# A last mixture on rows that carry their own norm, and a gated add shared by three engines

### What is the reference?

```python
x = x + L0_xcond(ln(x), ctx, ...)      # attention, 16 heads
x = x + L0_ffn(ln(x), ...)             # attention in two classes of tokens
x = x + L1_xcond(ln(x), ctx, ...)      # attention
x = x + L1_ffn(ln(x), Wg, We, be)      # the one-expert layer
x = x + L2_xcond(ctx, ln(x), ...)      # attention in a window
x = x + L2_ffn(ln(x), ...)             # first mixture: best of 8 experts, and a shared one
x = x + L3_xcond(ln(x), ctx, ...)      # attention ("attention 3")
x = x + L3_ffn(ln(x), ...)             # last mixture
```

```python
def L1_ffn(h, Wg, We, be):
    probs = softmax(h @ Wg)
    best = argmax(probs)                          # each expert takes cap tokens, in order
    mask = one_hot(best); gate = sum(probs * mask)
    mask = mask * (cumsum(mask) - 1 < cap)        # the rest get nothing
    return gate * kept * (h @ We + be)            # as the kernel computes it

def L3_ffn(x, Wr, br, W1, b1, W2, b2):
    expert = argmax(x @ Wr.T + br)                # 8 experts
    h = relu(x @ W1[expert].T + b1[expert])       # 128 -> 512
    return h @ W2[expert].T + b2[expert]          # 512 -> 128
```

### Which lines change?

**Rows.** X becomes a part of `x_rows`: each row has 131 numbers, the 128 of x, the token's number (moved up so that a spare row reads as a place out of bounds), and the row's two norm numbers, rstd and -mean * rstd. The last mixture scatters these rows, unnormalised. The router's weights are centred once (in the first mixture), so that the raw rows can be multiplied by them, and the logits are scaled by rstd where they are kept. Normalised rows in ACT are gone. An expert step now normalises its tile on DVE behind the load, and adds the output bias to the raw rows; the output add takes this sum. So each finished row is x + y and is scattered straight to the output; the rows without a token are out of bounds and are dropped. The pair work starts at unit 3, the groups are of 12, 8, 4, 4 and 4 tiles, and one of them is left behind the loop.

**One-expert layer.** ACT makes the root first, gates only every second chunk of four tiles, POOL adds those, and DVE does the other chunks' gating and adding in one operation. The next norm is made in two halves. The four evacuations for the next layer come between the gatings.

The rows and the tables:

```diff
-        X = sb("X", [128, TILES, D])
+        x_rows = sb("x_rows", [128, TILES, D + 3])
+        X = x_rows[:, :, 0:D]
+        row_rstd, row_nmr = x_rows[:, :, D + 1], x_rows[:, :, D + 2]
...
-        GROUP_TILES = [[(8 * q, 8) for q in range(GROUPS)], [(0, 8), (8, 12), (20, 4), (24, 4), (28, 4)]]
+        GROUP_TILES = [[(8 * q, 8) for q in range(GROUPS)], [(0, 12), (12, 8), (20, 4), (24, 4), (28, 4)]]
...
-        KEEP_AT, BEST_AT, RANK_AT = {8: 0, 14: 1, 16: 2}, {9: 0, 15: 1, 17: 2}, {10: 0, 16: 1}
-        PAIR_AT, PAIRS = 5, 13
+        KEEP_AT, BEST_AT, RANK_AT = {8: 0, 12: 1, 14: 2, 16: 3}, {9: 0, 13: 1, 15: 2, 17: 3}, {10: 0, 14: 1, 16: 2}
+        PAIR_AT, PAIRS = 3, 15
```

SP, the last mixture:

```diff
+                if m == 1:
+                    return
                 ys_rows = ys_dram[SLOTS * 128:, :].rearrange("(t p) d -> p t d", p=128)
```

POOL:

```diff
-                    if l == 3 and u in (12, 13, 14):
-                        scatter(1, 0, 3 * (u - 12), min(3 * (u - 12) + 3, 8))
+                    if l == 3 and u >= 12:
+                        scatter(1, 0, 3 * (u - 12), 3 * (u - 12) + 3)
...
+            def mixture1():
+                pool.wait_ge(x_updated, TILES * 3)
+                for c in range(0, CHUNKS, 2):
+                    xc = X[:, c * TPC:c * TPC + TPC, :]
+                    pool.wait_ge(y_gated, TPC * (c // 2 + 1))
+                    pool.tensor_tensor(xc, Yt[:, c * CHUNK:c * CHUNK + CHUNK].rearrange("p (t d) -> p t d", d=D), xc,
+                                       ALU.add).then_inc(y_added, 1)
...
+                    if m == 0:
+                        pool.indirect_dma_start(ys_dram[:, :], row, y, None).then_inc(rows_out[i], 16)
+                    else:
+                        pool.indirect_dma_start(out_rows, row, y, None, bounds_check=TOK - 1,
+                                                oob_is_err=False).then_inc(rows_out[i], 16)
```

DVE, in `keep_logits`:

```diff
-                v.tensor_tensor(part(1, 0, q), psT[:, at:at + NE * n].rearrange("p (t e) -> p e t", e=NE),
-                                rb[:, :].unsqueeze(2).broadcast_to([128, NE, n]), ALU.add).then_inc(logits_kept, 1)
+                v.wait_ge(group_norm, (first + n) // 2)
+                lg = part(1, 0, q)
+                v.tensor_tensor(lg, psT[:, at:at + NE * n].rearrange("p (t e) -> p e t", e=NE),
+                                row_rstd[:, first:first + n].unsqueeze(1).broadcast_to([128, NE, n]), ALU.mult).then_inc(logits_kept, 1)
+                v.wait_ge(logits_kept, 2 * q + 1)
+                v.tensor_tensor(lg, lg, rb[:, :].unsqueeze(2).broadcast_to([128, NE, n]), ALU.add).then_inc(logits_kept, 1)
```

DVE, the one-expert layer:

```diff
+                def add_gated(t):
+                    ins = v.scalar_tensor_tensor(X[:, t, :], Yt[:, t * D:t * D + D], gate[:, 1, t:t + 1], X[:, t, :], ALU.mult, ALU.add)
...
+                pairs = CHUNKS // 2
+                for i in range(pairs + 1):
+                    if i < pairs:
+                        for t in range((2 * i + 1) * TPC, (2 * i + 2) * TPC - 1):
+                            add_gated(t)
+                    if i > 0:
+                        for t in range(8 * i - 8, 8 * i):
+                            tile_stats(4, t)
+                    if i == 2:
+                        finish_first = norms_of(4, slice(0, TILES // 2), 0)
+                    if i < pairs:
+                        v.wait_ge(y_added, i + 1)
+                        add_gated((2 * i + 2) * TPC - 1)
+                    if i == pairs - 1:
+                        finish_first()
```

DVE, an expert step of the last mixture:

```diff
+                def normalise_tile(k):
+                    x = rows_at(k)
+                    v.wait_ge(tile_loaded[k % 4], loads(1, k))
+                    wait_reuse(v, e_turned, before + k - 1)
+                    v.tensor_scalar(tile_xn[k % 2], x[:, 0:D], x[:, D + 1:D + 2], x[:, D + 2:D + 3], ALU.mult, ALU.add).then_inc(e_scaled, 1)
...
+                    if m == 1 and live(0):
+                        if k + 1 < tiles:
+                            normalise_tile(k + 1)
+                        v.wait_ge(e_scaled, before + k + 1)
+                        x = rows_at(k)[:, 0:D]
+                        v.tensor_tensor(x, x, b2_all[:, bass.ds(expert(j) * D, D)], ALU.add).then_inc(e_res, 1)
...
                         v.tensor_tensor(ys[b // 4 % 2][:, 128 * c:128 * c + 128], psO[b % 2][:, 0:128],
-                                        b2_all[:, bass.ds(expert(b) * D, D)], ALU.add).then_inc(e_y, 1)
+                                        rows_at(b)[:, 0:D], ALU.add).then_inc(e_y, 1)
```

ACT, the one-expert layer:

```diff
-                for c in range(4):
+                rstds(3)
+                for c in range(2):
                     take_a(c)
-                rstds(3)
...
-                for k in range(CHUNKS):
+                for k in range(0, CHUNKS, 2):
                     for t in range(k * TPC, k * TPC + TPC):
                         row = Yt[:, t * D:t * D + D]
                         act.activation(row, row, ACT.Copy, scale=gate[:, 1, t:t + 1]).then_inc(y_gated, 1)
-                    if k < 4:
-                        take_z(4 + k)
+                    take_z(k)
+                    take_z(k + 1)
+                root_of(4, slice(0, TILES // 2), 0)
```

PE, attention 3:

```diff
                 def turn_pair(p):
-                    pe.wait_ge(row_norm, 2 * p + 2)
                     for t in range(2):
-                        mm = pe.transpose(psY[:, 128 * t:128 * t + 128], rows_of_x[1][:, 2 * p + t, 0:D], ident)
+                        mm = pe.transpose(psY[:, 128 * t:128 * t + 128], X[:, 2 * p + t, :], ident)
```

More of the change, by code:

```diff
@@ L214, in build @@
         sc2 = [work[1][:, CHUNK * i:CHUNK * i + CHUNK] for i in range(2)]
-        xl = [work[1][:, 2 * CHUNK + TPC * (D + 2) * i:2 * CHUNK + TPC * (D + 2) * (i + 1)] for i in range(2)]
+        xl = [work[1][:, 2 * CHUNK + TPC * (D + 3) * i:2 * CHUNK + TPC * (D + 3) * (i + 1)] for i in range(2)]
         th = [xl[i][:, 0:CHUNK] for i in range(2)]
@@ L257, in build @@
         ys = xts
+        by_tile = lambda x: x.rearrange("p (t d) -> p t d", d=D)
         by_row = lambda x, m: x[:, 0:TPC * ROW[m]].rearrange("p (t d) -> p t d", d=ROW[m])
         to_row = [sb(f"to_row{i}", [128, TPC], U32) for i in range(2)]
+        tile_xn = [xn[0][:, i, :] for i in range(2)]
         xT = [Pr[i][:, 0:128] for i in range(2)]
@@ L1091, in last_groups @@
             def last_groups():
-                v.wait_ge(group_norm, 16)
-                for t in range(30, TILES):
-                    v.tensor_scalar(rows_of_x[1][:, t, 0:D], X[:, t, :], rstd[:, t:t + 1], nmr[:, t:t + 1],
-                                    ALU.mult, ALU.add).then_inc(row_norm_v, 1)
-                for q in (3, 4):
-                    keep_logits(q)
-                    best_of(1, q)
-                    rank_of(1, q, rank_at(q))
-                    place(1, q)
+                keep_logits(4)
+                best_of(1, 4)
+                rank_of(1, 4, rank_at(4))
+                place(1, 4)
             def dispatch():
@@ L1445, in expert_step @@
                         wait_reuse(v, rows_out[i], outs_ahead(m, k))
[L1446 to L1447 removed]
+                        numbers = by_row(xl[i], m)[:, 0:j + 1, D]
+                        if m == 0:
+                            v.tensor_tensor(to_row[i][:, 0:j + 1], numbers, spare_row[:, k - j:k + 1], ALU.max).then_inc(row_nos, 1)
+                        else:
+                            v.tensor_scalar(to_row[i][:, 0:j + 1], numbers, float(NOWHERE), None, ALU.add).then_inc(row_nos, 1)
                     if live(0):
@@ L1577, in four_roots @@
                     act.activation(lnw[:, 5, ts], lnw[:, 4, ts], ACT.Exp, scale=-0.5).then_inc(group_root, 1)
-                def normalise_rows(first, last):
-                    act.wait_ge(group_norm, 2 * (first // 4) + 2)
-                    for t in range(first, last):
-                        act.activation(rows_of_x[1][:, t, 0:D], X[:, t, :], ACT.Identity, bias=nmr[:, t:t + 1],
-                                       scale=rstd[:, t:t + 1]).then_inc(row_norm, 1)
                 def turned(u):
@@ L2245, in expert_step @@
                     if live(0):
-                        if m == 0:
-                            pe.wait_ge(e_scaled, k + 1)
-                        else:
-                            pe.wait_ge(tile_loaded[k % 4], loads(m, k))
+                        x = by_row(xl[k // 4 % 2], 0)[:, j, 0:D] if m == 0 else tile_xn[s]
+                        pe.wait_ge(e_scaled, before + k + 1)
                         wait_reuse(pe, e_xT, before + k - 1)
-                        pe.transpose((psT, psY)[s][:, 0:128], by_row(xl[k // 4 % 2], m)[:, j, 0:D], ident).then_inc(e_turned, 1)
+                        pe.transpose((psT, psY)[s][:, 0:128], x, ident).then_inc(e_turned, 1)
                     if live(1):
```

219 lines of the change are left out of this document (107 added, 112 removed).

### What did one profiled run look like?

One profiled execution on the slowest core, in us unless ns is written; L12 is line 12 of the kernel. 1 busy time (PEld: TensorE's weight loads), 2 busy tenths in 40 slices (PEclk: granted clock), 3 DMA queues, 4 the chain that ended last, 5 costly groups with the idle time before them and its releaser, 6 DMA issues. The chain is left out here.

```text
span 1097.7 us, 32356 instructions
## 1 busy us (share of the span) xinstructions
PE 938.4 (85%) x12720; PEld 709.1 (65%) x12720; DVE 754.9 (69%) x1651; ACT 596.6 (54%) x1231; POOL 377.3 (34%) x415
## 2 busy tenths in 40 slices
PE   4689998988889998999976689999978999976993
PEld 2457775455666764677754566679835777755992
DVE  4678786646888857888857676657487888761443
ACT  2656565653556654666646675246654676612561
POOL 5033320425333211333200003846723326064442
PEclk8899999989999999999999799999989999967996
DMA  8499980000000000000020001123310112111225
GB/s 248 134 334 322 290 208 3 1 7 5 2 2 3 3 2 1 2 2 3 3 92 1 1 3 57 45 62 91 99 34 17 35 32 68 50 37 54 71 72 170
DMA packets 82013, 73.12 MB, mean 67 GB/s; under 512 B 7600, under 2 KB 77168, under 8 KB 81872
## 3 DMA queue, kind: packets, MB, share of 16 engines
q1 hardware_dynamic: 76656, 61.49, 20.2%
q0 software_dynamic: 4544, 9.36, 2.5%
q10 hardware_dynamic: 672, 0.27, 0.1%
HBM read 24.42 MB, written 46.46 MB: 65 GB/s over the span
## 5 line engine op out<-in xcount | busy, mean ns | idle before, releaser
L1591 ACT ACTIVATE P_t<-ps_pt 128x512 f32<-128x512 f32 x256 | 146.0, 596 | 137.3 <-PE ps_pt L1914 132.3
L1928 PE MATMUL psT<-VB,P_t 128*64 128x18 f32 x4096 | 165.9, 214 | 26.9 <-ACT P_t L1591 19.9
L1928 PEld LDWEIGHTS psT<-VB,P_t 128*64 128x64 f32 x4096 | 140.4, 137 | 66.0 <-ACT P_t L1591 48.6
L956 DVE TENSOR_REDUCE mx<-ps_sc 128x16 f32<-128x1024 f32 x128 | 150.1, 1215 | 16.7 <-PE ps_sc L1902 16.6
L1914 PE MATMUL ps_pt<-cst,work 128*128 128x128 f32 x1024 | 151.5, 281 | 0.0
L967 DVE TENSOR_TENSOR work<-ps_sc,mx 128x1024 f32<-128x1024 f32 x128 | 150.2, 1215 | 0.0
L1554 ACT ACTIVATE work<-work 128x1024 f32<-128x1024 f32 x128 | 128.2, 1048 | 34.3 <-DVE work L967 34.0
L1914 PEld LDWEIGHTS ps_pt<-cst,work 128*128 128x128 f32 x1024 | 112.2, 142 | 5.5 <-ACT work L1554 1.5
L640 POOL TENSOR_TENSOR kbh<-KT,cst 128x512 f32<-128x512 f32 x64 | 65.2, 1039 | 140.2 <-PE ps_sc L1902 107.0
L640 POOL TENSOR_TENSOR rt<-KT,cst 128x512 f32<-128x512 f32 x64 | 65.5, 1044 | 117.5 <-PE ps_sc L1902 117.4
L763 POOL DMA_INDIRECT ys_dram<-work,to_row x78 | 76.4, 979 | 73.0 <-DVE to_row L1446 38.5
(11 more groups left out here) (333 smaller groups left out, 1658.4 us busy)
## 6 DMA issues: line engine op xcount, KB each, us to landing
xs_dram<-slots SPq DMA_DIRECT2D x1, 17160.0 KB, 57.7
xs_dram<-slots SPq DMA_DIRECT2D x1, 17028.0 KB, 123.0
QT<-ys_dram SPq DMA_DIRECT2D x8, 512.0 KB, 6.1
work<-xs_dram SPq DMA_DIRECT2D x39, 65.0 KB, 1.9
work<-xs_dram SPq DMA_DIRECT2D x39, 64.5 KB, 1.9
VB<-L_ffn_W1b_in SPq DMA_DIRECT2D x8, 258.0 KB, 2.6
ctxT<-ctxT_in SPq DMA_DIRECT2D x4, 512.0 KB, 6.9
X<-x_in SPq DMA_DIRECT2D x4, 512.0 KB, 8.0
```

What stands on the lines that cost most here:

```text
L956: v.tensor_reduce(mx4[:, :, HPR * t:HPR * t + HPR], sc[:, :, HPR * t:HPR * t + HPR], AX.X, ALU.max).then_inc(max_ready, 1)
L1591: act.activation(P_t[:, 512 * c:512 * c + 512], ps_pt[:, 512 * (c % 2):512 * (c % 2) + 512], ACT.Copy).then_inc(p_evac, 1)
L1928: mm = pe.matmul(psT[64 * b:64 * b + 64, 144 * t + 18 * g:144 * t + 18 * g + 18], P_t[:, at:at + 64], VB[:, UNIT * u + 2 * t + b, g, :, :] ...
```

### How long did it take before?

| | |
|---|---|
| median of 3 runs | 1104.2 us (1101.93 to 1104.84) |
| the profiled execution | 1099.49 us, its span 1097.7 us |
| busy, of the span | PE 85%, DVE 69%, PEld 65%, ACT 54%, POOL 34% |
| mean granted clock of PE | 0.949 |
| one-expert layer, 556.0 to 613.6 | PE 34.14 busy, DVE 40.19, ACT 31.91, POOL 0.24 |
| last part, 1079.5 to 1097.7 | PE 0, DVE 5.20, POOL 0.96; DMA share 0.84 |

### Faster or slower?

Faster: a run takes 3.3% less time than it did.

The changed kernel took 1066.3 us (median of 4, 1059.1 to 1074.3) against 1103.4: a ratio of 0.967, with an interval of 0.959 to 0.974. In a second set it was 1066.4 (median of 6, 1058.8 to 1073.2) against 1105.1, 0.965 (0.961 to 0.968). The forecast was 1071, in a range of 1058 to 1089. The profiled execution took 1059.11, with a span of 1057.2. Medians here are over all executions, while ratios leave out those more than 1.5% above the fastest of their kernel (one of ys_path, three of best, all at a lower granted clock).

What follows compares the result with a forecast made beforehand. No engine was near full in the handover, where POOL's scatters came last; PE bound the expert loop. From 1104.2, -8.5 - 1.4 - 17 + 9 - 15.5 = -33.4 gave 1070.8, so 1071, range 1058 to 1089.

Steps and rivals of the forecast that it cites:

- the ring: Expert loop: scatter moves into the next weight copy and holds it, tying DVE and POOL at 2.15 us a step.
- rival 1: Expert loop stays on PE's 1.90 us period, so its term is 0 and the time 1062; chance 0.16.
- the mark: Handover: POOL's release of PE's clock matmuls, two scatters before the end; more than 15 us behind X's last update meant wrong.
- the first transposition: Handover's end: the first expert transpose on PE near 976.4 was a sign of being right.
- Layer: One-expert layer: two waits on ACT go, -4.1 us at the norm's root and -4.4 behind the gates, -8.5 in all.
- Rival 5: One-expert layer: POOL's adds hold DVE's fused adds, 5.8 us lost, layer gives -2.7, time 1076.6; chance 0.08.
- Attention 3: Attention before the last mixture: PE's pair transposes no longer wait for normalised rows, less added work; -1.4 us.
- Handover: Last attention to experts: fewer groups and POOL scatters left after the attention's loop; -17 us, bounds -12 and -19.
- Loop: Expert loop: extra DVE work lengthens 35 steps by 0.25 us each, +9 us; bounds 0 and +26.
- the slack of 0.58 against 0.48: Expert loop: PE's matmuls start 0.58 us after their transposed rows; DVE's added 0.48 us a step just fits.
- Rival 2: Expert loop: bounds check lengthens each scatter, 3.5 us per 0.1; 1081.5 at 0.3 more, 1092 at 0.6; chance 0.14.
- Tail: Program end: read back, eight additions and four stores go, ending when the last scatter lands plus closing; -15.5 us.

Runs made afterwards that it cites:

- ys_path: Changed kernel, but finished rows go by unchecked scatter into the DRAM buffer, which SP copies to the output at the end: 1072.7 us, 0.971 of before.
- best: Changed kernel with three places for the experts' weights and 22 PE clock matmuls in the handover instead of 26: 1067.0 us, 0.959 of before.
- dve_adds: Changed kernel, but in the one-expert layer DVE itself adds the chunks that ACT gates and POOL adds nothing: 1062.5 us, one execution.
- last_only: Changed kernel with the one-expert layer and the norm behind it put back as before: 1081.0 us, 0.978 of before.
- norm_late: Changed kernel, but DVE normalises the next tile at the end of an expert step, behind the copy of transposed rows: 1075.4 us, 0.975 of before.
- tb: Changed kernel with three places for an expert's weights instead of two, so the copy waits for an older relu: 1063.5 us, 0.964 of before.

### Why was the prediction right, and where it was not?

The time came out 4.5 below the forecast, by two errors that partly cancel: the loop took 6.7 less than its term, the tail gave 2.4 less. That it lies so near is in part luck: the ring for which the loop's +9 stood isn't there, and 1066.3 is as near to rival 1's 1062, the loop on PE's own period, as to 1071.

Of the forecast's signs two came: the mark stands 10.7 behind the last update's start, and the first transposition is at 973.46 (976.4 forecast). Three of its signs of being right did not: the end lies 4.8 and not 2 to 3 behind the last scatter's start, no copy beside a scatter took more than 0.50, and the period is neither 2.1 to 2.2 nor PE's 1.90. One of its signs of being wrong came: beside POOL's, fused adds took 0.53 on average (2.12 / 4).

**Layer**, -8.5 forecast, -9.8 measured: right in both halves. From the variance to the first evacuation of this layer it went from 7.9 to 3.3 (-4.6 for -4.1), behind the gates from 23.3 to 18.7 (-4.6 for -4.4); the rest, 0.6, was won between. Rival 5's hold exists, but cost 1.5 in all (0.98 and 0.48 on two sets of four adds), not 5.8. The Trainium skill, SBUF — State Buffer, section "SBUF: two separate sides", says that of a VectorE operation with two SBUF inputs and a GpSimd operation that reads SBUF the one that starts second waits for the other. The trace and dve_adds agree (2.12 beside POOL's add, 1.13 without). Where DVE does statistics at that time nothing is lost (eight take 1.63 from 590.97 on, beside POOL's add at 591.07, and 1.64 with POOL idle).

**Attention 3**, -1.4 forecast. The middle, which holds the first mixture too, went from 306.8 to 306.6 and 307.2, but the clock hides the term there. The units alone, from the first row maximum of the scores to the last update of X, took 136.5 before, with no half-speed stretch in them, and 137.0 after, with 3.4 us of it. In the ten traces that have the changed kernel's units they took 136.5 to 143.8, with 3.4 to 20.0 us at half speed; a straight line through these, an estimate, gives 135.3 at none and 0.44 more for each us at half speed. So the term is near -1.2. PE's waits ahead of the pairs' transposes, 7.1 in all before, are gone. The sum behind the -1.4 is loose, though: with all its listed parts (-4.3 + 1.0 + 1.4 + 0.95 + 0.5) it is -0.45, and single parts were not tried.

**Handover**, -17, measured -17.7, or -16.1 where the half-speed stretch at its start lasts 17.1 instead of 13.7 (19.9, in last_only, ys_path, norm_late and dve_adds). The chain was sized right: last update to last places took 8.2, for 8.7 forecast.

**Loop**, +9, measured +2.3. The scatter did move into the next copy, as forecast (1044.53 and 1044.56). The step that failed is what was to follow: "That closes a ring over DVE and POOL", at 2.15. Its price, a hold to 0.15 behind the scatter's end, came from a copy that started 0.51 into the scatter; a copy that begins with the scatter isn't held so, and what begins 0.43 or more into it is held only for the short remainder. ys_path shows that the ring doesn't close for an unchecked scatter either (1.98). The 0.05 to 0.06 a step that were lost come from the other bound that the forecast had named and called fitting, the slack of 0.58 against 0.48: DVE's step is in a ring with the matmuls, the relu and the two places for weights, its slack is down to about 0.1, and each hold goes through. tb takes the ring away and the loss with it. Rival 2 is half seen: the checked scatter starts 1.07 behind the output add's start, behind a register move, and the unchecked one of ys_path 0.56 behind it, but it is hardly longer (0.98 for 0.96), and POOL had the room.

**Tail**, -15.5, measured -13.1: the mechanism is right, the closing was sized at 2.4 behind the last scatter's start and took 4.8. SP saw the last rows landed at 1054.57, 2.1 behind the start of the last scatter; POOL's closing step ran until 1056.70, 4.5 us after it began. In the kernel before the same step took 4.5 as well, beside the read back, where it cost nothing. The step in both (duration in ns: least, median, most; first and last start), changed and before:

```profile
L117 POOLq DRAIN  x1: 4470/4470/4470, 1052.2 to 1052.2; - x1
...
L117 POOLq DRAIN  x1: 4455/4455/4455, 1079.6 to 1079.6; - x1
```

What it does in that time isn't shown.

### What carries over to other kernels?

Before an operation goes into a loop that one engine bounds, follow the ring that goes through its engine and through every buffer that is reused: a slack that "just fits" is gone, and every later disturbance shows; one more buffer gave all of it back here. An idle gap on one engine is a place for an operation only if its reader's queue, on the other engine, can wait as long too. When the thing behind which a closing step was hidden goes, the closing step is the new end.

### What did the runs show of the hardware that was not expected?

An indirect scatter on POOL holds some of DVE's operations, and mostly in its later part. Copies that start 0.04 ahead of it to 0.17 into it take 0.43 to 0.50; a normalising that starts 0.38 into it takes 0.33 to 0.34, and one that starts 0.42 to 0.52 into it 0.51 to 0.60. The addition of the bias, which reads two tiles in SBUF, takes 0.27 to 0.34 however late in the scatter it starts. The checked scatter has a register move ahead of it and starts 0.76 after the move. POOL's closing step took 4.5 us in both kernels, although only in one did the program wait for it. And PE's half-speed stretches, in part 3.4 us long and in part 6.8 to 13.7, fall in part at different places in two executions of the same program; the fastest and the slowest of its first four executions lie 15 us apart, at mean granted clocks of 0.967 and 0.948.
